# Third layer norm's row statistics taken tile by tile inside the cross attention, and the experts' biases split later in the routing

## Chip, cores and metric

One NeuronCore of one Trainium2 chip. The metric is the device time of one launch in microseconds; the kernel before has a median of 1250.81 us over 3 runs (1246.38 to 1252.05).

## What is computed

A pre-norm decoder layer on x of 16 x 256 tokens with 128 features (4,096 tokens, 32 tiles of 128):

```python
x = x + attn(layernorm(x))            # delta-rule attention, two FIR branches, gate
x = x + xattn(layernorm(x), ctx_768)  # 16 heads of 64, 64 keys per batch
x = x + ffn(layernorm(x))             # 8 experts, top 2 of them for each token

def _layernorm(x, axis=-1, eps=1e-05):
    m = jnp.mean(x, axis=axis, keepdims=True)
    v = jnp.var(x, axis=axis, keepdims=True)
    return (x - m) / jnp.sqrt(v + eps)
# ffn, for the normalised tokens xf
logits = xf @ gate_w
top_w, top_idx = jax.lax.top_k(logits, TOP_K)
h = jax.nn.gelu(jnp.einsum('td,edf->tef', xf, w1) + b1, approximate=False)
y = jnp.einsum('tef,efd->ted', h, w2) + b2
out = jnp.einsum('ted,te->td', y, combine)
```

The change touches the third norm, between the cross attention and the feed-forward, and the preparation of b1 and b2.

## The kernel before

Each stage is a block of hand-written engine programs that talk through semaphores. All engines meet at a barrier when a block ends (in the trace: line 1865 for the cross attention's), so nothing of the next block starts before the last instruction of the one before. Nothing is scheduled by a tool: an engine does its instructions in the order in which its function writes them.

**Cross attention** (`cross_attention`, from line 1854). After its weights are prepared, a loop runs over turns; turn i handles tile i of 128 tokens. The work of one tile runs from engine to engine: PE computes scores, DVE takes the rows' maxima (L2016) and subtracts them (L2018), ACT takes the exponentials (L1971), DVE sums them (L2009) and inverts the sums (L2011), POOL multiplies (L1940), PE transposes (L2092) into `turned`, ACT writes the transposed probabilities' high half (L1965), DVE the low half (L2024), PE multiplies with the values, and DVE adds the result to the token tile (L2001, `add`). Several tiles are in flight: within turn i DVE does the sums of tile i+1, the maxima of tile i+2, the add of tile i-1 and the low half of tile i, in this order. Into most turns PE and ACT also fit the preparation of the next keys or values (L2116, L1962, L1968), which the dictionary `prepare_at` places; the last turns have fewer of them.

**Sparse feed-forward** (`sparse_experts`, from line 2128). POOL first fills constants, the last of them `one_hot` (L2276), and then raises `constants`. SP fetches the gate weights and b1 and b2. ACT splits b1 and b2 into fp16 halves (L2317, L2318) once they are loaded and `constants` is raised, then waits for `var_ready`. DVE takes, for 32 tiles, the sums (L2366, `bn_stats`) and then the means and variances (L2369, `bn_aggr`), and raises `var_ready`; ACT takes the root (L2320), DVE inverts it (L2373) and forms the shift (L2375). Then the tiles are normalised, the groups of four in turn by DVE (L2381, even groups) and ACT (L2325, odd ones). PE transposes group after group (L2538), ACT copies each out of PSUM (L2334) and writes the fp16 high half of the rows (L2336), POOL the low half (L2282), and PE multiplies with the gate (L2529), one group behind. After its last normalisation DVE forms the low half of b1 and b2 (L2387). With all logits ready, DVE picks two experts for each token (L2394 to L2413), PE counts the places (L2546, L2550), DVE turns them into block lists (L2416 to L2482, with POOL and ACT tagging, L2289 and L2343), and the loop over 71 blocks of 128 rows follows: gather, two matrix products, scatter. A last pass adds the two experts' rows to x.

The matmuls of the block loop wait for `b_low`, so the split of the biases has to be done by then, and not before.

Of the kernel before, what the change touches and what calls it, by code (L numbers as in the profile page):

```python
# [5 lines left out]
F32 = mybir.dt.float32  # L6
F16 = mybir.dt.float16
I32 = mybir.dt.int32
ALU = mybir.AluOpType
ACT = mybir.ActivationFunctionType  # L10
AX = mybir.AxisListType

P = 128
B, L, D = 16, 256, 128
TILES = B * L // P
H, DH = 4, 32
C = 32
# [6 lines left out]
E, F = 8, 512  # L24
# [58 lines left out]
class Shared:  # L83
# [128 lines left out]
    def hold_experts(self, nc, ctx):  # L212
        self.expert_w = ctx.enter_context(nc.sbuf_tensor("expert_w", [P, E, 4, F], F16))

    def fetch_split_experts(self, sp):
# [1638 lines left out]
def cross_attention(nc, g, w):  # L1854
# [9 lines left out]
    WS = 64.0  # L1864
    with ExitStack() as ctx:
        sb = lambda n, s, d: ctx.enter_context(nc.sbuf_tensor(n, s, d))
        sem = lambda n: g.semaphore(nc, n)
# [24 lines left out]
        p_ready, pt_ready, pt_hi, pt_lo = sem("xa_p_ready"), sem("xa_pt_ready"), sem("xa_pt_hi"), sem("xa_pt_lo")  # L1892
        pv_ready, added = sem("xa_pv_ready"), sem("xa_added")
        block = ctx.enter_context(nc.Block())

# [80 lines left out]
        def _(dve):  # L1976
            step = Chain(dve, dve_steps)
# [21 lines left out]
            def add(i):  # L1999
                dve.wait_ge(pv_ready, i + 1)  # L2000
                nc.vector.scalar_tensor_tensor(out=g.x[:, i, :], in0=score[i % 2][:, 0:D], scalar=1 / WS,  # L2001
                                               in1=g.x[:, i, :], op0=ALU.mult, op1=ALU.add).then_inc(added, 1)

            dve.wait_ge(bias_added, 4)
            for i in TURNS:
# [16 lines left out]
                if i >= 0:  # L2022
                    dve.wait_ge(pt_hi, i + 1)
                    nc.vector.tensor_tensor(pt16[:, 1], turned[:], pt16[:, 0], ALU.subtract).then_inc(pt_lo, 1)  # L2024
            add(TILES - 1)
            dve.wait_ge(added, TILES)

# [100 lines left out]
def sparse_experts(nc, g, w):  # L2128
# [9 lines left out]
    with ExitStack() as ctx:  # L2138
# [12 lines left out]

        stats = sb("fstats", [P, TILES, 6], F32)
        mean_var = sb("fmean_var", [P, TILES, 2], F32)
        rstd = sb("frstd", [P, TILES], F32)
# [57 lines left out]
        b_high, b_low = sem("ff_b_high"), sem("ff_b_low")  # L2212
        var_ready, root_ready, scales_ready = sem("ff_var_ready"), sem("ff_root_ready"), sem("ff_scales_ready")
        normed = (sem("ff_normed_even"), sem("ff_normed_odd"))
# [98 lines left out]
        def _(act):  # L2313
            act.wait_ge(loaded, 16 * 5)
            act.wait_ge(constants, 1)
            for dst, spare_dst, src in ((b1h, b1_high, b1), (b2h, b2_high, b2)):
                nc.scalar.activation(dst[0:E], src[0:E], ACT.Copy, scale=WS).then_inc(b_high, 1)  # L2317
                nc.scalar.activation(spare_dst[C:C + E], src[C:C + E], ACT.Copy, scale=WS).then_inc(b_high, 1)  # L2318
            act.wait_ge(var_ready, 1)
            nc.scalar.activation(rstd[:], mean_var[:, :, 1], ACT.Sqrt, bias=g.eps5[:]).then_inc(root_ready, 1)  # L2320
# [9 lines left out]
            for i in range(GROUPS):  # L2330
                if i % 2 == 0 and i + 3 < GROUPS:
                    normalise(i + 3)
                act.wait_ge(turned, i + 1)
                nc.scalar.activation(xt[:, i % 2], pt[i % 2][:], ACT.Copy).then_inc(xt_ready, 1)  # L2334
                act.wait_ge(normed[i % 2], i // 2 + 1)
                nc.scalar.activation(rows[:, group(i), 0], xn[:, group(i)], ACT.Copy).then_inc(rows_high, 1)  # L2336
            act.wait_ge(gap_ready, 1)
            nc.scalar.activation(max2[:], max2[:], ACT.Exp).then_inc(exp_ready, 1)
# [24 lines left out]
        def _(dve):  # L2363
            step = Chain(dve, dve_steps)
            for t in range(TILES):
                step(nc.vector.bn_stats(stats[:, t, :], g.x[:, t, :]))  # L2366
            step.settle()
            for t in range(TILES):
                step(nc.vector.bn_aggr(mean_var[:, t, :], stats[:, t, :]))  # L2369
            step.settle()  # L2370
            dve.sem_inc(var_ready, 1)
            dve.wait_ge(root_ready, 1)
# [6 lines left out]
            for i in range(0, GROUPS, 2):  # L2379
# [3 lines left out]
                last.then_inc(normed[0], 1)  # L2383
            dve.wait_ge(b_high, 4)
            dve.wait_ge(constants, 1)
            for dst, high, src in ((b1h, b1_high, b1), (b2h, b2_high, b2)):
                nc.vector.scalar_tensor_tensor(out=dst[C:C + E], in0=src[C:C + E], scalar=WS, in1=high[C:C + E],  # L2387
                                               op0=ALU.mult, op1=ALU.subtract).then_inc(b_low, 1)

            wide = lambda a: a[:].unsqueeze(2).to_broadcast([P, TILES, E])  # L2390
            flat = lambda a: a.rearrange("p t e -> p (t e)")

            def pick(one, values, largest):
# [9 lines left out]
                step.settle()  # L2403

            dve.wait_ge(logits_ready, 1)
            logits = pl[:, 0:TILES * E]
# [6 lines left out]
            nc.vector.tensor_tensor(max2[:], max2[:], max1[:], ALU.subtract).then_inc(gap_ready, 1)  # L2413

            dve.wait_ge(places_ready, 1)
            step(nc.vector.tensor_scalar(blocks_int[:], places[:, TILES * E:TILES * E + E], float(P - 1), None, ALU.add))  # L2416
# [256 lines left out]
```

## Time and profile before

| | |
|---|---|
| three runs | 1246.38, 1250.81, 1252.05 us; median 1250.81 |
| the profiled execution: its own time | 1243.24 us |
| its span, first to last instruction | 1241.5 us |
| mean granted TensorE clock | 0.817 of 2.4 GHz |
| busy: PE, PE weight loads, DVE, ACT, POOL | 68%, 49%, 67%, 50%, 31% of the span |
| cross attention's turns | about 736 to 954 us |
| from the barrier to the last gate product | 954 to 986 us |
| picks, places, lists | 986 to 1025 us |
| loop over blocks, last pass | 1025 to 1241 us |

Times in the rows are microseconds from the start of the span. A timeline row gives the start, the length, the engine, the line, the operation, output and input tiles, their shape and the count; in square brackets stand the engine's idle time before it and what ended that. Where a row counts several instructions its length runs from the first's start to the last's end, and consecutive instructions of an engine overlap a little.

### The profile page before, as it was taken

The page shows a single profiled execution, that of the slowest core. Times are in us where ns is not written, and L with a number is a line of the kernel's source. Part 1 is how long each engine was busy: PE and PEld are TensorE (multiplying, and loading weights), DVE is VectorE, ACT ScalarE, POOL GpSimd, SP SyncE. Part 2 cuts the span into 40 slices and gives each one's busy share as a digit, 9 for nine tenths or more (in the row PEclk, how much of TensorE's full clock was granted, in tenths as well). Part 3 has the DMA queues.
Part 4 walks back from the last instruction along what each step waited for, and adds up shares of the span by engine and source line. Part 5 has one row for each costly group of instructions (what it writes and reads, how often), then busy time and mean ns, then how long its engine had stood idle before and what let it go on. Part 6 is the DMA issues. An engine that isn't in the chain of part 4 may idle for free. (4 is left out here: it accounts for less than half of the span.)

```text
span 1241.5 us, 29349 instructions
## 1 busy us (share of the span) xinstructions
PE 846.7 (68%) x10618; PEld 613.3 (49%) x10618; DVE 835.0 (67%) x1900; ACT 616.8 (50%) x1143; POOL 386.9 (31%) x429
## 2 busy tenths in 40 slices
PE   3895664455763489956733568999984737988980
PEld 2553443344553246635623445666653626666660
DVE  6446768869988644654899638878886484555555
ACT  4565342166767843347742545566553524444443
POOL 0233547312000012430000213223332356777771
PEclk9996556579895589978867569999997558999996
DMA  7110000022210366630000200000000201111117
GB/s 215 58 68 18 0 1 0 1 99 84 97 60 1 130 205 229 225 97 16 1 1 0 107 29 1 1 2 1 1 1 2 68 0 44 53 51 52 51 53 211
DMA packets 63669, 72.48 MB, mean 58 GB/s; under 512 B 7192, under 2 KB 52272, under 8 KB 63072
## 3 DMA queue, kind: packets, MB, share of 16 engines
q1 hardware_dynamic: 59040, 61.98, 15.1%
q0 software_dynamic: 4544, 9.32, 2.5%
q8 instruction: 60, 0.98, 0.3%
q14 instruction: 25, 0.20, 0.0%
HBM read 43.36 MB, written 13.24 MB: 46 GB/s over the span
## 5 line engine op out<-in xcount | busy, mean ns | idle before, releaser
L1940 POOL TENSOR_TENSOR xes<-xes,xrs 128x1024 f32<-128x1024 f32 x32 | 60.8, 1902 | 166.7 <-DVE xrs L2011 166.7
L2348 ACT ACTIVATE fh<-ff 128x512 f32<-128x512 f32 x71 | 42.4, 597 | 103.0 <-PE ff L80 101.9
L2309 POOL DMA_INDIRECT ff_y<-fys,fto_row x71 | 74.6, 1051 | 25.6 <-issue 17.7
L2296 POOL DMA_INDIRECT fxg<-ff_rows,ffrom_row x71 | 69.0, 972 | 25.7 <-issue 20.1
L2507 DVE COPY fys<-ff 128x128 f32<-128x128 f32 x71 | 20.7, 291 | 71.3 <-PE ff L2598 71.3
L80 PE MATMUL ff<-fxb,expert_w 128*128 128x128 f16 x284 | 65.0, 229 | 0.0
L78 PE MATMUL ff<-fxb,expert_w 128*128 128x128 f16 x284 | 65.0, 229 | 0.0
L2582 PE MATMUL ff<-fone_hot,fb1h 128*128 x284 | 63.4, 223 | 1.0
L79 PE MATMUL ff<-fxb,expert_w 128*128 128x128 f16 x284 | 62.8, 221 | 0.0
L1097 ACT ACTIVATE wide_tt<-s_tt 32x256 f16<-32x256 f16 x128 | 53.0, 414 | 7.6 <-POOL wide_ak L1003 5.7
L1397 ACT ACTIVATE fir_rows_out<-fir_acc 128x323 f32<-128x323 f32 x64 | 28.0, 441 | 57.2 <-PE fir_acc L1418 56.8
L78 PE MATMUL xscore<-xvw,xpt 128*128 128x128 f16 x256 | 46.4, 224 | 14.0 <-DVE xpt L2024 14.0
L1433 PE MATMUL fir<-fir_pick,fir_rows_out 128*128 128x64 f32 x256 | 55.7, 299 | 0.0
L2594 PE MATMUL ff<-expert_w,fh 128*128 x284 | 55.0, 275 | 0.9 <-DVE fh L2493 0.7
L2009 DVE TENSOR_REDUCE xmx<-xes 128x16 f32<-128x1024 f32 x32 | 39.0, 1219 | 23.1 <-ACT xes L1971 23.1
L2024 DVE TENSOR_TENSOR xpt<-xturned,xpt 128x1024 f16<-128x1024 f32 x32 | 39.2, 1224 | 22.2 <-ACT xpt L1965 22.2
L2493 DVE TENSOR_TENSOR fh<-fh 128x512 f16<-128x512 f32 x71 | 48.6, 685 | 3.1 <-ACT fh L2353 3.1
L2596 PE MATMUL ff<-expert_w,fh 128*128 x284 | 50.7, 219 | 0.0
L1433 PEld LDWEIGHTS fir<-fir_pick,fir_rows_out 128*128 128x128 f32 x256 | 38.1, 188 | 23.5 <-issue 15.7
L2016 DVE TENSOR_REDUCE xmx<-xscore 128x16 f32<-128x1024 f32 x32 | 37.2, 1162 | 14.9 <-PE xscore L80 14.9
L1928 POOL TENSOR_SCALAR xminus_ident<-ident 128x128 f16<-128x128 f32 x1 | 0.5, 530 | 148.8 <-POOLq L246 148.8
L1167 DVE COPY wide_ak<-s_ak 32x512 f16<-32x512 f16 x128 | 42.9, 335 | 5.6 <-POOL wide_ak L1003 4.2
(490 smaller groups left out, 3543.4 us busy)
## 6 DMA issues: line engine op xcount, KB each, us to landing
toep<-fir_rows SPq DMA_DIRECT2D x32, 646.0 KB, 3.9
expert_halves<-expert_half SPq DMA_DIRECT2D x8, 512.0 KB, 2.6
s_vb<-vb SPq DMA_DIRECT2D x16, 256.0 KB, 2.3
s_ak<-ak SPq DMA_DIRECT2D x16, 256.0 KB, 2.3
wide_ak<-arena SPq DMA_DIRECT2D x16, 256.0 KB, 2.3
expert_w<-expert_halves SPq DMA_DIRECT2D x4, 1024.0 KB, 8.5
arena<-ff_y SPq DMA_DIRECT2D x8, 512.0 KB, 7.2
x_tok<-in_x SPq DMA_DIRECT2D x4, 512.0 KB, 5.1
```

Source lines behind the costliest of these rows:

```text
L78: bass_tensor.matmul(out, ah, bh, start=start, stop=False, **kw)
L79: bass_tensor.matmul(out, ah, bl, start=False, stop=False, **kw)
L80: return bass_tensor.matmul(out, al, bh, start=False, stop=stop, **kw)
L1097: last = nc.scalar.activation(wide_tt[rows, k, :, :, c, :].rearrange("p a h n -> p (a h) n"), s_tt[rows, q, k].rearrange("p a h n -> p (a ...
L1433: nc.tensor.matmul(out, from_rows[:, 0:P], pick[:].rearrange("p c t -> p (c t)"), start=True, stop=False, skip_group_check=True)
L1940: nc.gpsimd.tensor_tensor(heads(es, i), heads(es, i), rs[:, i % DEEP].unsqueeze(2).to_broadcast([P, XH, SKV]), ALU.mult).then_inc(p_ready, 1)
L2296: nc.gpsimd.indirect_dma_start(xg[:, b % XBUF], None, rows_store.ap(), bass.IndirectOffsetOnAxis(from_row[:, b:b + 1], axis=0)).then_inc(g ...
L2309: nc.gpsimd.indirect_dma_start(y_store.ap(), bass.IndirectOffsetOnAxis(to_row[:, b:b + 1], axis=0), ys[:, b % YBUF], None).then_inc(scatte ...
L2493: nc.vector.tensor_tensor(h16[:, b % HBUF, 1], h32[:, b % 2], h16[:, b % HBUF, 0], ALU.subtract).then_inc(h_low, 1)
L2582: nc.tensor.matmul(out, b1h[:, cols], one_hot[:, at].rearrange("p e n -> p (e n)"), start=True, stop=False)
L2594: nc.tensor.matmul(py[b % 2][:, 0:2 * D], h16[:, b % HBUF, 0, c], w2[:, 2 * c * D:2 * c * D + 2 * D], start=c == 0, stop=False, skip_group ...
L2596: nc.tensor.matmul(out, h16[:, b % HBUF, 1, c], w2[:, 2 * c * D:2 * c * D + D], start=False, stop=False, skip_group_check=True)
```

## The change

`row_sums` and `mean_var` become tensors of the outer scope. Inside the cross attention's turns, behind the low half of tile i, DVE takes the sums of tile i-2 (from turn 2 on) and the means of tile i-3 (from turn 3 on); what is left of them follows the last add. The block of the feed-forward starts with the root. The split of the biases moves on ACT from the block's start to behind the last group's rows, and on DVE from behind the normalisation to behind the picks.

```diff
     def hold_experts(self, nc, ctx):
+        self.row_sums = ctx.enter_context(nc.sbuf_tensor("row_sums", [P, TILES, 6], F32))
+        self.mean_var = ctx.enter_context(nc.sbuf_tensor("mean_var", [P, TILES, 2], F32))
...
+            def sum_rows(i):
+                dve.wait_ge(added, i + 1)
+                nc.vector.bn_stats(g.row_sums[:, i, :], g.x[:, i, :]).then_inc(rows_summed, 1)
+
+            def mean_of_rows(i):
+                dve.wait_ge(rows_summed, i + 1)
+                nc.vector.bn_aggr(g.mean_var[:, i, :], g.row_sums[:, i, :]).then_inc(rows_known, 1)
...
+                if i >= 2:
+                    sum_rows(i - 2)
+                if i >= 3:
+                    mean_of_rows(i - 3)
             add(TILES - 1)
-            dve.wait_ge(added, TILES)
+            sum_rows(TILES - 2)
+            sum_rows(TILES - 1)
+            for i in range(TILES - 3, TILES):
+                mean_of_rows(i)
+            dve.wait_ge(rows_known, TILES)
...
         @block.scalar
         def _(act):
-            act.wait_ge(loaded, 16 * 5)
-            act.wait_ge(constants, 1)
-            for dst, spare_dst, src in ((b1h, b1_high, b1), (b2h, b2_high, b2)):
-                nc.scalar.activation(dst[0:E], src[0:E], ACT.Copy, scale=WS).then_inc(b_high, 1)
-                nc.scalar.activation(spare_dst[C:C + E], src[C:C + E], ACT.Copy, scale=WS).then_inc(b_high, 1)
-            act.wait_ge(var_ready, 1)
             nc.scalar.activation(rstd[:], mean_var[:, :, 1], ACT.Sqrt, bias=g.eps5[:]).then_inc(root_ready, 1)
...
                 nc.scalar.activation(rows[:, group(i), 0], xn[:, group(i)], ACT.Copy).then_inc(rows_high, 1)
+            act.wait_ge(loaded, 16 * 5)
+            act.wait_ge(constants, 1)
+            for dst, spare_dst, src in ((b1h, b1_high, b1), (b2h, b2_high, b2)):
+                nc.scalar.activation(dst[0:E], src[0:E], ACT.Copy, scale=WS).then_inc(b_high, 1)
+                nc.scalar.activation(spare_dst[C:C + E], src[C:C + E], ACT.Copy, scale=WS).then_inc(b_high, 1)
             act.wait_ge(gap_ready, 1)
...
         @block.vector
         def _(dve):
-            for t in range(TILES):
-                step(nc.vector.bn_stats(stats[:, t, :], g.x[:, t, :]))
-            step.settle()
-            for t in range(TILES):
-                step(nc.vector.bn_aggr(mean_var[:, t, :], stats[:, t, :]))
-            step.settle()
-            dve.sem_inc(var_ready, 1)
             dve.wait_ge(root_ready, 1)
...
-            dve.wait_ge(b_high, 4)
-            dve.wait_ge(constants, 1)
-            for dst, high, src in ((b1h, b1_high, b1), (b2h, b2_high, b2)):
-                nc.vector.scalar_tensor_tensor(...).then_inc(b_low, 1)
...
+            dve.wait_ge(constants, 1)
             dve.wait_ge(logits_ready, 1)
...
             nc.vector.tensor_tensor(max2[:], max2[:], max1[:], ALU.subtract).then_inc(gap_ready, 1)
 
+            dve.wait_ge(b_high, 4)
+            for dst, high, src in ((b1h, b1_high, b1), (b2h, b2_high, b2)):
+                nc.vector.scalar_tensor_tensor(...).then_inc(b_low, 1)
             dve.wait_ge(places_ready, 1)
```

The order of DVE's instructions across the end of the cross attention, before. The names: `xpt` is the halves of the transposed probabilities, `xmx` and `xrs` the rows' maxima or sums and their inverses, `x_tok` the tokens.

```order
L2009 TENSOR_REDUCE xmx<-xes 128x16
L2011 RECIPROCAL xrs<-xmx 128x16
L2001 SCALAR_TENSOR_TENSOR x_tok<-xscore,x_tok 128x128
L2024 TENSOR_TENSOR xpt<-xturned,xpt 128x1024
L2001 SCALAR_TENSOR_TENSOR x_tok<-xscore,x_tok 128x128
L2024 TENSOR_TENSOR xpt<-xturned,xpt 128x1024
L2001 SCALAR_TENSOR_TENSOR x_tok<-xscore,x_tok 128x128
L1865 UNCONDITIONAL_BRANCH
L2362 UNCONDITIONAL_BRANCH
L2366 BN_STATS fstats<-x_tok 128x6 x32
L2369 BN_AGGR fmean_var<-fstats 128x2 x32
L2373 RECIPROCAL frstd<-frstd 128x32
```

The same place of the changed kernel, from the last turn on (its line 2035 is line 2024 of before, 2004 is 2001):

```order
L2004 SCALAR_TENSOR_TENSOR x_tok<-xscore,x_tok 128x128
L2035 TENSOR_TENSOR xpt<-xturned,xpt 128x1024
L2009 BN_STATS row_sums<-x_tok 128x6
L2013 BN_AGGR mean_var<-row_sums 128x2
L2004 SCALAR_TENSOR_TENSOR x_tok<-xscore,x_tok 128x128
L2009 BN_STATS row_sums<-x_tok 128x6 x2
L2013 BN_AGGR mean_var<-row_sums 128x2 x3
L1867 UNCONDITIONAL_BRANCH
L2379 UNCONDITIONAL_BRANCH
L2383 RECIPROCAL frstd<-frstd 128x32
L2385 SCALAR_TENSOR_TENSOR fshift<-mean_var,frstd 128x32
L2391 TENSOR_SCALAR fxn<-x_tok,mean_var,frstd 128x128 x16
```

Sixty-four instructions left the place behind the barrier. Five of them now stand between the last add and the barrier, and the others are in the turns, a pair in each turn behind the low half.

ACT at the start of the feed-forward, before:

```order
L1965 ACTIVATE xpt<-xturned 128x1024 x2
L1865 UNCONDITIONAL_BRANCH
L2312 UNCONDITIONAL_BRANCH
L2317 ACTIVATE fb1h<-fb 8x512
L2318 ACTIVATE fb_high<-fb 8x512
L2317 ACTIVATE fb2h<-fb 8x128
L2318 ACTIVATE fb_high<-fb 8x128
L2320 ACT_TABLE_LOAD
L2320 ACTIVATE frstd<-fmean_var,eps 128x32
L2325 ACTIVATE fxn<-x_tok,fshift,frstd 128x128 x8
```

And in the changed kernel:

```order
L1968 ACTIVATE xpt<-xturned 128x1024 x2
L1867 UNCONDITIONAL_BRANCH
L2330 UNCONDITIONAL_BRANCH
L2332 ACT_TABLE_LOAD
L2332 ACTIVATE frstd<-mean_var,eps 128x32
L2337 ACTIVATE fxn<-x_tok,fshift,frstd 128x128 x8
```

The four copies of the biases left this place, and the load of the root's table is the first thing that ACT does behind the barrier.

## Rows read from the trace of the kernel before

**Rows 1.** Chain that ended last, 900 to 1064 us: start, length, what
```profile
962.82 0.33 ACT frstd L2320
963.17 0.36 DVE frstd L2373
963.56 0.20 DVE fshift L2375
...
967.56 1.88 PE ff L2529 x8
969.44 0.95 PE ff L2538 x4
970.38 1.51 PE ff L2529 x8
```

**Rows 2.** Timeline of all engines around the barrier, 953 to 965 us
```profile
953.35 0.29 DVE L2001 SCALAR_TENSOR_TENSOR x_tok<-xscore,x_tok 128x128 f32<-128x128 f32 x1 [2.34 <-PE xscore L80]
...
954.15 0.30 POOL L2259 MEMSET frank<- 128x1 f32 x8 [10.19 <-POOLq L1865]
...
956.78 1.89 POOL L2276 TENSOR_TENSOR fone_hot<-ident 128x1024 f16<-128x1024 f32 x1
...
960.78 1.28 ACT L2320 ACT_TABLE_LOAD   x1
...
963.91 1.63 DVE L2381 TENSOR_SCALAR fxn<-x_tok,fmean_var,frstd 128x128 f32<-128x128 f32 x6 [0.16 <-DVE fshift L2375]
...
965.18 0.45 PE L2538 MATMUL ff<-ident,fxn 128*128 128x128 f32 x1 [11.87 <-DVE fxn L2381]
```

**Rows 3.** DVE's groups of instructions by line: count, total busy, mean ns, idle before
```profile
L2366 DVE BATCH_NORM_STATS2 fstats<-x_tok 128x6 f32<-128x128 f32 x32 | 6.3, 274 | 0.5 <-PEq L1865 0.5
...
L2369 DVE BATCH_NORM_AGGREGATE fmean_var<-fstats 128x2 f32<-128x6 f32 x32 | 2.2, 151 | 0.0
```

**Rows 4.** DVE's timeline in two usual turns of the cross attention
```profile
867.37 1.23 DVE L2024 TENSOR_TENSOR xpt<-xturned,xpt 128x1024 f16<-128x1024 f32 x1 [0.25 <-ACT xpt L1965]
869.23 1.22 DVE L2009 TENSOR_REDUCE xmx<-xes 128x16 f32<-128x1024 f32 x1 [0.63 <-ACT xes L1971]
...
874.16 1.23 DVE L2024 TENSOR_TENSOR xpt<-xturned,xpt 128x1024 f16<-128x1024 f32 x1 [0.89 <-ACT xpt L1965]
```

**Rows 5.** DVE's timeline in a late turn without an idle time
```profile
919.90 1.21 DVE L2009 TENSOR_REDUCE xmx<-xes 128x16 f32<-128x1024 f32 x1
```

**Rows 6.** Timeline of all engines in the same turn, 921 to 924 us
```profile
921.48 1.90 POOL L1940 TENSOR_TENSOR xes<-xes,xrs 128x1024 f32<-128x1024 f32 x1 [3.18 <-DVE xrs L2011]
...
923.60 0.53 PEld L2092 LDWEIGHTS xturned<-ident,xes 128*128 128x128 f32 x5 [0.41 <-POOL xes L1940]
```

**Rows 7.** Timelines: DVE's copies and scalings beside POOL's memsets, two places
```profile
301.57 7.58 DVE L1167 COPY wide_ak<-s_ak 32x512 f16<-32x512 f16 x3
302.09 6.92 POOL L1006 MEMSET ak<- 128x8192 f16 x1 [45.64 <-DMA s_ak<-ak]
...
551.47 0.52 POOL L1514 MEMSET m_pad<- 128x512 f32 x1 [2.77 <-POOLq L1275]
...
551.66 0.47 DVE L1599 TENSOR_SCALAR m<-m 4x128 f32<-4x128 f32 x1
```

**Rows 8.** Stretches: length, busy PE, PEld, DVE, ACT, POOL, PEclk, DMA share, GB/s
```profile
957.00:957.20 0.20, 0.00 (x0) 0.00 (x0) 0.20 (x2) 0.00 (x0) 0.20 (x1) 0.50 0.01 3
...
974.00:976.00 2.00, 2.00 (x11) 2.00 (x12) 0.00 (x0) 2.00 (x6) 1.16 (x1) 0.50 0.36 103
```

**Rows 9.** Timelines of DVE and ACT, 940 to 1020 us: biases, exponential, places
```profile
968.14 1.66 DVE L2387 SCALAR_TENSOR_TENSOR fb1h<-fb,fb_high 8x512 f16<-8x512 f32 x1
...
995.45 0.17 DVE L2416 TENSOR_SCALAR fblocks_int<-ff 128x8 int32<-128x8 f32 x1 [4.00 <-PE ff L2550]
...
983.82 1.28 ACT L2338 ACT_TABLE_LOAD   x1
991.49 0.23 ACT L2338 ACTIVATE fmax<-fmax 128x32 f32<-128x32 f32 x1 [6.38 <-DVE fmax L2413]
```

More of the change, by code:

```diff
@@ L1893, in cross_attention @@
         pv_ready, added = sem("xa_pv_ready"), sem("xa_added")
+        rows_summed, rows_known = sem("xa_rows_summed"), sem("xa_rows_known")
         block = ctx.enter_context(nc.Block())
@@ L2150, in sparse_experts @@
         one_hot = sb("fone_hot", [P, E, P], F16)
-        stats = sb("fstats", [P, TILES, 6], F32)
-        mean_var = sb("fmean_var", [P, TILES, 2], F32)
+        mean_var = g.mean_var
         rstd = sb("frstd", [P, TILES], F32)
@@ L2212, in sparse_experts @@
         b_high, b_low = sem("ff_b_high"), sem("ff_b_low")
-        var_ready, root_ready, scales_ready = sem("ff_var_ready"), sem("ff_root_ready"), sem("ff_scales_ready")
+        root_ready, scales_ready = sem("ff_root_ready"), sem("ff_scales_ready")
         normed = (sem("ff_normed_even"), sem("ff_normed_odd"))
@@ L2383, in _ @@
                 last.then_inc(normed[0], 1)
-            dve.wait_ge(b_high, 4)
-            dve.wait_ge(constants, 1)
-            for dst, high, src in ((b1h, b1_high, b1), (b2h, b2_high, b2)):
-                nc.vector.scalar_tensor_tensor(out=dst[C:C + E], in0=src[C:C + E], scalar=WS, in1=high[C:C + E],
-                                               op0=ALU.mult, op1=ALU.subtract).then_inc(b_low, 1)
             wide = lambda a: a[:].unsqueeze(2).to_broadcast([P, TILES, E])
@@ L2413, in _ @@
             nc.vector.tensor_tensor(max2[:], max2[:], max1[:], ALU.subtract).then_inc(gap_ready, 1)
+            dve.wait_ge(b_high, 4)
+            for dst, high, src in ((b1h, b1_high, b1), (b2h, b2_high, b2)):
+                nc.vector.scalar_tensor_tensor(out=dst[C:C + E], in0=src[C:C + E], scalar=WS, in1=high[C:C + E],
+                                               op0=ALU.mult, op1=ALU.subtract).then_inc(b_low, 1)
             dve.wait_ge(places_ready, 1)
```

## The prediction, made before the changed kernel ran

> **What bounds the kernel here.** I read the chain that ended last first, because the place in question lies behind a barrier. Between 954 and 986 us the chain runs through the statistics, the root, the first normalised tiles and then PE, without a gap of more than a few tenths [rows 1]. The timeline around the barrier says what the other engines do meanwhile [rows 2]. The last add ends at 953.35 + 0.29 = 953.64, the barrier releases at 954.15, so the exit costs 0.51 us. From the release to the root it is 962.82 - 954.15 = 8.67 us, in which PE does nothing: it had been idle for 11.87 us when its first transpose started. DVE fills these 8.67 us with 32 sums in 6.3 us and 32 means in 2.2 us [rows 3]. ACT copies the biases and loads the root's table inside this time, so neither costs anything now.
>
> Inside the cross attention I looked for room on DVE, in the timelines. In a usual turn DVE waits 0.63 us for the exponentials after the low half of a tile, and again 0.25 us or, in every other turn, 0.89 us before the next low half [rows 4]. A pair placed between the two has 0.63 us that nobody misses and 0.25 us more before the low half is late. Two late turns, both without a preparation of keys or values, have no such idle time: L2009 starts at once [rows 5].
>
> **The change, part by part.**
>
> *A. The stretch from the release to the root.* All 64 instructions go away. What is late next is the table: the load is now ACT's first instruction behind the barrier, it takes 1.28 us [rows 2], and I allow 0.05 us around it. The stretch becomes 1.33 us instead of 8.67: -7.34 us.
>
> *B. Five instructions between the last add and the barrier.* The sums of tile 30 need nothing new. The sums of tile 31 wait for the add, and the means of tile 31 wait for these sums. A dependent step on DVE starts about 0.04 us after the one before has ended (963.17 + 0.36 to 963.56, [rows 1]). So the path grows by 0.27 + 0.15 [rows 3] + 2 x 0.04 = +0.50 us. It is 0.42 if the waits are free and 0.65 if the other three means push as well (3 x 2.2/32 = 0.2, half of it hidden under the sums).
>
> *C. The pairs in the turns.* Back to back, one sum takes 6.3/32 = 0.20 us and one mean 2.2/32 = 0.07 us [rows 3], and neither waits for anything of its own turn: together 0.27 us, at most 0.27 + 0.15 = 0.42 us if they don't overlap. Both are less than the 0.63 us of the usual turn, so there the cost is nothing. It is the wait for the exponentials that hides them, and if that cover went, 0.25 us would still be there. In the two tight turns the pair delays the sums, their inverse and POOL's multiplication. POOL ends at 921.48 + 1.90 = 923.38 and the transposes start at 923.60 [rows 6]. If some 0.08 us of that is the way of a semaphore, 0.14 us are slack, and 0.27 - 0.14 = 0.13 us remain, twice: +0.26 us. Ends: nothing, and 2 x 0.42 = 0.84 us.
>
> *D. POOL's constants now lie beside the first normalisation.* POOL's last constant, one_hot, starts 956.78 - 954.15 = 2.63 us behind the release and takes 1.89 us, so until 4.52 us. Before, DVE did sums then. Now DVE's first normalisation comes 1.33 + (963.91 - 962.82) = 2.42 us behind the release, and group 0 (four tiles, 0.26 to 0.27 us apart, [rows 2]) would be done at 3.55 us. Twice the trace shows an operation of this family held beside POOL [rows 7]: of DVE's copies that had begun at 301.57, one stood until the memset that POOL began at 302.09 was over (309.01; DVE's row ends at 309.15), so POOL gets in between two instructions of a row; and a scaling of 4 rows by 128 took 0.47 us, until 552.13, where the memset ended at 551.99. By these rows the second tile of group 0 stands until 4.52 + 0.10 us, and the fourth is done at 5.14 instead of 3.55 us: 1.6 us late. Not all of it reaches the end. Today PE has 967.56 - 962.82 = 4.74 us from the root to the first gate product, which waits for ACT's copy, and that product's group takes 1.88 instead of the usual 1.51 us [rows 1]; the next transposes start 969.44 - 962.82 = 6.62 us behind the root, 7.95 us behind the release. With the late group 0 PE starts at 5.28, has transposed two groups at 5.28 + 2 x 0.95 = 7.18 [rows 1], goes on at once with a gate group at the usual 1.51, and reaches the same point at 8.7: +0.75 us. Ends: nothing, and 1.9 us. I take 0.75 because both held operations are of DVE's one-input kind, as L2381 is.
>
> The Trainium skill ("SBUF — State Buffer", "Who interferes with whom") names `tensor_scalar` among the operations that can hold the port pair shared with GpSimd, and says that the one that comes first keeps it for its whole instruction. By that rule the sum is the one that I give; were L2381 outside such a mode, it would be the first rival's.
>
> *E. The biases, moved.* Behind the last rows ACT's four copies push the exponential's table, which is loaded at 983.82, to a later time; but ACT idles for 6.38 us between that load and the exponential at 991.49 [rows 9], several times what four copies of 8 rows take (today all four lie between POOL's last constant, 956.78 + 1.89, and the table's load at 960.78, so in 2.1 us, [rows 2]). Nothing. DVE's two splits, of which the longer takes 1.66 us, come in front of the 4.00 us for which DVE waits for PE's counts [rows 9]. Even 2 x 1.66 = 3.3 us fits, and beside an idle POOL they should be shorter. Nothing again; if PE's counts came early by more than 0.7 us, the rest would show. At the old place DVE had nothing to do behind them, so leaving it gains nothing. PE also waits for the gate weights: the small DMAs had their last traffic by 957.2 us [rows 8], 3.05 us behind the release, and PE wants them at 3.7 us at the earliest. No SP or POOL instruction moves.
>
> **Sum.** -7.34 + 0.50 + 0.26 + 0.75 = -5.8 us. All later steps hang on the logits one behind the other, so I let them shift as they are. The profiled execution would go from 1243.24 to 1237.4 us. It is itself 7.6 us faster than the median of the three runs, so the prediction is made from the median: 1250.81 - 5.8 = **1245.0 us**, 0.47% less. A measurement of this kernel tells about 0.5% (6.25 us) from no change; the forecast lies just inside.
>
> **Rivals.**
>
> 1. *one_hot holds nobody.* L2381 takes its two factors from memory, unlike the held scalings, and DVE's 32 sums, partly beside POOL's constants, took 0.20 us each all the same [rows 3]. Then D is nothing: -6.6 us, 1244.2 us, just over the 0.5%. Chance 0.22.
>
> 2. *The clock comes back earlier.* PE's idle time shrinks from 11.87 us to about 5. In the stretch from 964 to 986 us the granted clock is 0.50, 1.2 GHz [rows 8], and PE is its bound. At 2.4 GHz up to half of its 20 us would go, until ACT's two copies a group bound it: about 8 us more, -14 us, 1237 us. Against it: the clock was at 0.50 for 20 us of full work there, and had fallen before the idle time. Chance 0.06.
>
> 3. *The table is loaded before the release.* Then ACT's first instruction hides and A is 1.3 us larger, of which the gate weights' arrival takes some: -7 us, 1243.8 us. The order of instructions speaks against it. Chance 0.04.
>
> 4. *The pairs lengthen the turns: slower.* If the two instructions with their waits took longer than 0.63 + 0.25 = 0.88 us on DVE, each of some 30 turns would grow by the excess. From 1.08 us a pair the gain of -6.1 us without C is gone, and at 1.3 us it is 30 x 0.42 = 12.6 us against 6.1: +6.5 us, 1257 us. Against it stand the single durations of 0.27 and 0.15 us [rows 3] and that both waits are for things done a turn ago. Chance 0.06.
>
> 5. *The gain is given back later.* The loop over blocks is a contest of PE, POOL's indirect DMAs and the clock's rise at its start, and may begin in a worse phase; 3 us back leave -3, 1248 us. That the biases' splits stick out by up to 2 us belongs here. Chance 0.12.
>
> **Numbers.** My forecast has 0.50. Over 0.5% faster: rivals 1 to 3 for the greater part and two fifths of the forecast, because it lies 0.4 us from the bound and the runs shown scatter by more: 0.42. Within 0.5%: 0.51. Slower: 0.07. The terms' ends give -7.3 (D and C nothing, B 0.42) to -4.0 us (B 0.65, C 0.84, D 1.9), so 1243.5 to 1246.8 us; with rival 5 and the scatter of the medians (three runs over 5.7 us) the range is 1238 to 1250 us, which leaves out rival 4 and rival 2 in its full size.
>
> **What would show it.** In the changed kernel's profile: the root 1.3 to 1.4 us behind the release; L2009 and L2013 in the turns inside the 0.63 us, with turns as long as now (874.16 - 867.37 = 6.8 us, [rows 4]); one of group 0's four normalisations stretched to over 1.5 us beside one_hot; PE's first transpose about 5.3 us behind the release, with a clock of 0.50; DVE still idle before the places. It would be wrong if turns grew, if the first transpose came at 3.7 us, or if PE ran at 2.4 GHz before the picks.

## The result

The changed kernel takes 1243.23 us, the median of 12 runs (1240.28 to 1245.74); the kernel before took 1249.66 us beside it (12 runs, 1244.91 to 1252.27). The two medians are 6.4 us apart, the means of the same runs (1248.68 and 1243.55) 5.1 us. The ratio, which goes by all the runs and not by the two medians, is 0.9959, with a 95% interval of 0.9942 to 0.9976: 5.1 us less, 0.41%. The forecast was 5.8 us less, 0.47%. Both ratios are inside the 0.5% that stand for no change here, though the interval leaves out a gain of nothing. One of e4's ten runs below was slow (1266.72 us at a granted clock of 0.725): its median counts it, its ratio does not.

The profiled executions alone would mislead: 1243.24 us before, 1243.27 us after, with the same span of 1241.5 us. The one of before lay 6.4 us under its median. What made it so short is taken apart below.

### The profile page after: what moved, and what is told of

The parts are those of the page before. It is cut to its first block and busy times, and to the rows that moved or that the text cites. A ratio compares the mean times of both kernels' runs of the same rounds, so it can differ in the third digit from the quotient of the medians.

```text
span 1241.5 us, 29348 instructions
## 1 busy us (share of the span) xinstructions
PE 850.7 (69%) x10618; PEld 615.4 (50%) x10618; DVE 837.5 (67%) x1900; ACT 616.8 (50%) x1143; POOL 389.0 (31%) x429
## 5 line engine op out<-in xcount | busy, mean ns | idle before, releaser
L78 PE MATMUL xscore<-xvw,xpt 128*128 128x128 f16 x256 | 47.2, 226 | 14.0 <-DVE xpt L2035 14.0
L80 PE MATMUL xscore<-xvw,xpt 128*128 128x128 f16 x256 | 47.0, 226 | 0.0
```

Of the source, the lines that this page charges most:

```text
L78: bass_tensor.matmul(out, ah, bh, start=start, stop=False, **kw)
L80: return bass_tensor.matmul(out, al, bh, start=False, stop=stop, **kw)
```

## The profile after

The chain that ended last, 900 to 1064 us (start, length, what), where [rows 1] stood before:

```profile
957.73 1.28 ACT L2332
960.13 2.73 DVE fxn L2391 x4
962.99 1.94 PE ff L2547 x8
964.93 1.71 PE ff L2538 x8
967.59 1.51 PE ff L2538 x8
```

The statistics are gone from the chain. It now goes from the table's load over the normalisations of group 0 to PE: two groups of transposes (1.94 us), a gate group, and from there on the pattern of before. The third group's transposes start at 964.93 + 1.71 = 966.64.

The timeline of all engines around the barrier, as in [rows 2] (start, length, engine, line, operation, count, idle time ahead of it):

```profile
956.32 0.29 DVE L2004 SCALAR_TENSOR_TENSOR x_tok<-xscore,x_tok 128x128 f32<-128x128 f32 x1 [2.14 <-PE xscore L80]
956.52 0.48 DVE L2009 BATCH_NORM_STATS2 row_sums<-x_tok 128x6 f32<-128x128 f32 x2
956.92 0.30 DVE L2013 BATCH_NORM_AGGREGATE mean_var<-row_sums 128x2 f32<-128x6 f32 x3
...
957.73 0.30 POOL L2277 MEMSET frank<- 128x1 f32 x8 [10.88 <-POOLq L1867]
957.73 1.28 ACT L2332 ACT_TABLE_LOAD   x1 [5.09 <-PEq L1867]
...
959.02 0.32 ACT L2332 ACTIVATE frstd<-mean_var,eps 128x32 f32<-128x32 f32 x1
...
960.13 7.62 DVE L2391 TENSOR_SCALAR fxn<-x_tok,mean_var,frstd 128x128 f32<-128x128 f32 x16 [0.17 <-DVE fshift L2385]
...
960.36 1.89 POOL L2294 TENSOR_TENSOR fone_hot<-ident 128x1024 f16<-128x1024 f32 x1
962.96 1.57 PEld L2547 LDWEIGHTS ff<-ident,fxn 128*128 128x128 f32 x8 [6.95 <-issue]
962.99 1.94 PE L2547 MATMUL ff<-ident,fxn 128*128 128x128 f32 x8 [6.71 <-DVE fxn L2391]
```

Behind the last add, DVE's five instructions end at 957.22, and the barrier releases at 957.73. The root starts 1.29 us behind the release. POOL begins `one_hot` at 960.36, 0.23 us behind DVE's first normalisation. The four normalisations that had been 0.26 to 0.27 us apart [rows 2] take 2.73 us together, so group 0 is ready at 962.86: the second of them started at 960.39, and took 1.94 us.

DVE in a usual turn, the place of [rows 4]:

```profile
868.58 1.23 DVE L2035 TENSOR_TENSOR xpt<-xturned,xpt 128x1024 f16<-128x1024 f32 x1 [0.25 <-ACT xpt L1968]
869.72 0.28 DVE L2009 BATCH_NORM_STATS2 row_sums<-x_tok 128x6 f32<-128x128 f32 x1
869.92 0.17 DVE L2013 BATCH_NORM_AGGREGATE mean_var<-row_sums 128x2 f32<-128x6 f32 x1
870.44 1.22 DVE L2020 TENSOR_REDUCE xmx<-xes 128x16 f32<-128x1024 f32 x1 [0.35 <-ACT xes L1974]
...
875.37 1.23 DVE L2035 TENSOR_TENSOR xpt<-xturned,xpt 128x1024 f16<-128x1024 f32 x1 [0.89 <-ACT xpt L1968]
```

The pair lies in the wait for the exponentials. That wait shrank from 0.63 to 0.35 us. The waits of 0.25 and 0.89 us ahead of the low halves, and the turn itself (875.37 - 868.58 = 6.79 us), are what they were.

DVE between the picks and the places, where the biases' splits are now (before, 1.66 us for the longer and an idle time of 4.00 us, [rows 9]):

```profile
988.76 0.68 DVE L2422 SCALAR_TENSOR_TENSOR fb1h<-fb,fb_high 8x512 f16<-8x512 f32 x1
989.37 0.27 DVE L2422 SCALAR_TENSOR_TENSOR fb2h<-fb,fb_high 8x128 f16<-8x128 f32 x1
992.51 0.17 DVE L2425 TENSOR_SCALAR fblocks_int<-ff 128x8 int32<-128x8 f32 x1 [2.87 <-PE ff L2559]
```

DVE still waits 2.87 us for PE's counts.

## Why the two profiled executions are equally long

| stretch, us | before | after | difference |
|---|---|---|---|
| start to the release | 954.15 | 957.73 | +3.58 |
| release to the third group's transposes | 15.29 | 8.91 | -6.38 |
| from there to the first gather of the loop | 56.01 | 55.87 | -0.14 |
| first gather to the end of the span | 216.05 | 218.99 | +2.94 |

The first line is the surprise. From the start of the last add to the release it is 0.80 us before (954.15 - 953.35, [rows 2]) and 1.41 after (957.73 - 956.32): +0.61, the five instructions. The add itself came 0.09 us later behind the last low half. From the first low half to the last it is 198.80 us before and 202.08 after. Nearly all of these 3.28 us lie in two turns: the first takes 8.38 instead of 6.77 us, and the one of tile 26 takes 8.68 instead of 7.02. The others agree to 0.02 us. (The last 0.4 us go the other way: the first low half came 0.40 us earlier after.)

The stretches around both, of after (length, then busy PE, PEld, DVE, ACT and POOL, then granted clock, DMA share, GB/s):

```profile
750.00:752.00 2.00, 0.14 (x3) 0.14 (x4) 2.00 (x3) 1.06 (x1) 0.32 (x1) 1.00 0.00 0
752.00:754.00 2.00, 2.00 (x26) 1.55 (x25) 1.97 (x3) 0.00 (x0) 0.62 (x1) 0.76 0.03 8
754.00:756.00 2.00, 2.00 (x10) 0.80 (x9) 1.80 (x3) 0.00 (x0) 1.28 (x1) 0.50 0.00 0
...
918.00:920.00 2.00, 0.00 (x0) 0.00 (x0) 1.97 (x4) 1.00 (x2) 1.52 (x1) 1.00 0.02 4
920.00:922.00 2.00, 1.78 (x5) 0.74 (x6) 2.00 (x5) 0.96 (x1) 0.00 (x0) 0.58 0.00 0
```

TensorE was nearly idle in the first and the fourth stretch, and the clock then fell to 0.50 (1.2 GHz) for some microseconds. In the profile of before TensorE was as idle there, and the clock stayed at 1.00:

```profile
750.00:752.00 2.00, 0.06 (x1) 0.00 (x0) 2.00 (x2) 0.90 (x1) 0.71 (x1) 1.00 0.00 0
752.00:754.00 2.00, 1.74 (x26) 1.54 (x27) 1.97 (x4) 0.16 (x1) 0.23 (x1) 1.00 0.04 8
```

The fall does not need the change. The kernel before, profiled twice more (runs e11 and e12 below), has both long turns: 8.39 and 8.69 us in one, 9.34 and 8.68 in the other, where tile 28's is the second long one. Of the changed kernel's relatives, e2, e5, e6, e8, e9 and e10 have neither. The idle time itself is the same in every profile: PE does nothing for 2.20 us in turn 0 and for 2.37 us in tile 26's and in tile 28's turn, with or without the pairs (in e7, with four, 2.68 us in the last two), and the clock falls behind it or does not. It fell in four of the ten profiles with pairs in the turns and in two of the four without, which are too few to say whether the pairs change how often. The first stretches of e11, the kernel before unchanged:

```profile
750.00:752.00 2.00, 0.46 (x9) 0.47 (x10) 2.00 (x3) 1.06 (x1) 0.00 (x0) 1.00 0.00 0
752.00:754.00 2.00, 2.00 (x21) 1.34 (x19) 1.97 (x3) 0.00 (x0) 0.94 (x1) 0.68 0.04 8
754.00:756.00 2.00, 2.00 (x10) 0.91 (x9) 1.48 (x3) 0.00 (x0) 0.96 (x1) 0.50 0.00 0
```

So the profile of before was one of the lucky executions: the six profiled ones with a long turn have a mean granted clock of 0.810 to 0.814, the eight without one 0.815 to 0.825. The whole launches show the same two kinds: of e5's eight, five took 1237.7 to 1239.2 us at 0.815 or 0.816, and three 1243.0 to 1243.2 us at 0.812 or 0.813. The profile of before was lucky behind the place as well, for its loop of 216.05 us is the shortest of all 14 profiles (the others: 216.9 to 220.2). A pair of profiles whose ends are equal hid a gain of 6.38 - 0.61 = 5.8 us at the place itself. The stretch between two events of one place, not the end of the span, is what can be compared.

## The experiments

In the table, "gate end" is the end of the last gate group, counted from the release; the third group's transposes start where the chain has them, or, in e8, where it passes them by, where the timeline has the first of them. All times are us. The runs e1 to e4, e5 to e8 and e9 to e12 each had runs of the kernel before beside them (medians 1249.39, 1245.92 and 1250.34), which the ratios take.

| kernel | root | first transpose | third group's transposes | gate end | median | ratio, 95% interval |
|---|---|---|---|---|---|---|
| before | +8.67 | +11.03 | +15.29 | +31.73 | 1249.66 | |
| after | +1.29 | +5.26 | +8.91 | +25.35 | 1243.23 | 0.9959, 0.9942 to 0.9976 |
| e1 after again | +1.30 | +5.26 | +8.91 | +25.36 | 1243.31 | 0.9953, 0.9933 to 0.9972 |
| e2 sums only | +7.92 | +10.28 | +14.54 | +30.98 | 1246.23 | 0.9991, 0.9968 to 1.0014 |
| e3 biases only | +8.66 | +11.02 | +15.28 | +31.73 | 1246.81 | 0.9996, 0.9975 to 1.0017 |
| e4 one_hot early | +1.30 | +3.66 | +7.92 | +24.36 | 1241.99 | 0.9945, 0.9922 to 0.9967 |
| e5 table early | +0.02 | +2.93 | +6.64 | +23.08 | 1238.93 | 0.9933, 0.9907 to 0.9958 |
| e6 both early | +0.02 | +2.90 | +6.64 | +23.08 | 1240.42 | 0.9937, 0.9912 to 0.9962 |
| e7 four pairs a turn | +1.30 | +5.26 | +8.91 | +25.35 | 1246.31 | 0.9997, 0.9976 to 1.0018 |
| e8 warm clock | +1.30 | +5.26 | +7.5 | +22.86 | 1240.34 | 0.9933, 0.9909 to 0.9958 |
| e9 kept warm, 2 | +0.02 | +2.88 | +6.29 | +17.55 | 1236.60 | 0.9895, 0.9868 to 0.9921 |
| e10 kept warm, 4 | +0.02 | +2.87 | +6.71 | +20.23 | 1236.03 | 0.9905, 0.9877 to 0.9934 |

**e1, the changed kernel again.** No edit.

> The changed kernel once more, for another profile. In its first profile the barrier's release came 3.6 us later than before (957.73 against 954.15) where the prediction had 0.76: 1.6 us of it in turn 1, ahead of the first added instruction, and 1.66 us in turn 26, both with PE at a granted clock near 0.5 for some 3 us. Theory: these stretches fall by chance, so this profile has them in other turns or not at all, the usual turns are as long as before, and the ratio is again 0.994 to 0.998. Rival: the pairs make PE's clock fall, so turn 26 has its stretch at 0.5 again.

0.9953: the gain holds. Its profile has the same offsets and again a long first turn (9.34 us); the second long turn is tile 28's (8.68 us) and no longer tile 26's. That does not tell chance from the rival, by which the pairs make the clock fall; e11 and e12, which have no pairs, show that it falls without them.

**e2 and e3, one half of the change each.** e2 keeps the sums in the turns and puts the biases back:

```diff
         def _(act):
+            act.wait_ge(loaded, 16 * 5)
+            act.wait_ge(constants, 1)
+            for dst, spare_dst, src in ((b1h, b1_high, b1), (b2h, b2_high, b2)):
+                nc.scalar.activation(dst[0:E], ...).then_inc(b_high, 1)
...
             nc.scalar.activation(rstd[:], mean_var[:, :, 1], ACT.Sqrt, bias=g.eps5[:]).then_inc(root_ready, 1)
```

> Only the sums and means are moved; the biases' copies stand in front of the root on ACT as before. Theory: ACT waits for POOL's constants, 4.65 us behind the release, copies for 1.97 us and loads the table for 1.28 us, so the root starts 7.9 to 8.0 us behind the release instead of 8.67 (before) or 1.29 (changed). With +0.5 us ahead of the barrier nothing is gained: ratio 0.999 to 1.001. Rival: the biases' part matters little, and the ratio is that of the whole change, 0.996.

e3 is the kernel before with only the biases moved (ACT's four copies behind the last group's rows, DVE's splits behind the picks).

> Only the biases' splits are moved; the sums and means stay behind the barrier. Theory: the root waits for the means, 8.6 us behind the release, and DVE's two splits lie in the 4.0 us before the places, at 1.0 us together: ratio 1.000. Rival: the splits stick out behind the picks and cost 1 us or more.

Neither gains anything (0.9991 and 0.9996, both intervals hold 1). ACT's timeline in e2 shows why the sums alone are worth so little:

```profile
959.66 0.63 ACT L2335 ACTIVATE fb1h<-fb 8x512 f16<-8x512 f32 x1 [9.67 <-POOLq L2297]
960.31 0.63 ACT L2336 ACTIVATE fb_high<-fb 8x512 f16<-8x512 f32 x1
960.96 0.31 ACT L2335 ACTIVATE fb2h<-fb 8x128 f16<-8x128 f32 x1
961.30 0.31 ACT L2336 ACTIVATE fb_high<-fb 8x128 f16<-8x128 f32 x1
961.62 1.28 ACT L2337 ACT_TABLE_LOAD   x1
962.92 0.32 ACT L2337 ACTIVATE frstd<-mean_var,eps 128x32 f32<-128x32 f32 x1
```

The copies wait for POOL's constants, 4.66 us behind the release (955.00). Copies and table bring the root to +7.92 instead of +8.67, and the 0.61 us of the tail take most of these 0.75 us back. In e3 ACT loads the table at once and then waits 7.38 us for the statistics:

```profile
954.52 1.28 ACT L2315 ACT_TABLE_LOAD   x1 [4.33 <-PEq L1865]
963.18 0.32 ACT L2315 ACTIVATE frstd<-fmean_var,eps 128x32 f32<-128x32 f32 x1 [7.38 <-DVEq L2371]
```

Two chains of almost the same length ended at the root. Either alone saves what the other leaves, 0.75 us or nothing. Both together save 7.4 us of it.

**e4, `one_hot` early.** POOL builds it in the cross attention, ahead of its loop over the turns.

```diff
+            nc.gpsimd.tensor_tensor(g.one_hot[:], ...).then_inc(bias_added, 1)
             for i in range(TILES):
                 pool.wait_ge(recip_ready, i + 1)
...
-            step(nc.gpsimd.tensor_tensor(one_hot[:], ...))
```

> The changed kernel with POOL's one_hot built inside the cross attention. Theory of the shared port: group 0's four normalisations take 1.1 instead of 2.73 us, PE's first transpose starts 3.7 instead of 5.26 us behind the release, and PE reaches the third group's transposes 7.9 to 8.0 instead of 8.91 us behind it: 0.9 us gained against the changed kernel. Rival: the normalisations are slow for another reason (two factors from memory, POOL's memsets) and stay at 2.7 us.

DVE's sixteen normalisations now take 4.19 us from end to end, where after had 7.62. Of these 3.43 us the hold by `one_hot` is 1.60 (1.94 instead of 0.34 us for the second of them); the rest is the last two, which took 1.25 us each beside POOL's low halves (L2300), and no longer meet these. PE starts at +3.66 instead of +5.26, and the third group's transposes at +7.92 instead of +8.91: `one_hot` costs 0.99 us of the path. The medians (1241.99 and, for e1 beside it, 1243.31) agree with that, within their scatter.

**e5 and e6, the table early; both early.** A root of a spare column behind ACT's last copy of the cross attention brings the table in ahead of the barrier; e6 adds e4's edit.

```diff
+            nc.scalar.activation(g.spare_root[:], g.eps5[:], ACT.Sqrt)
 
         @block.vector
```

> The changed kernel with one root of a constant taken by ACT behind its last copy in the cross attention, so that the table is loaded in ACT's idle time ahead of the barrier. Theory: the root starts 0.1 instead of 1.29 us behind the release; the first normalisation comes 1.2 us behind it, done at 2.3 us before one_hot begins at 2.63 us, so the port holds none of group 0, and the third group's transposes start at 6.7 us instead of 8.91, unless the gate's DMAs (3.05 us and a bit) hold PE, which gives 7.4: 1.5 to 2.2 us gained against the changed kernel. Rival: the table is loaded again behind the barrier and nothing changes.

> Both: one_hot and the table early. Theory: once group 0 is done before one_hot would begin, one_hot's place gives nothing more than it alone: third group's transposes at 6.7 to 7.4 us behind the release, ratio to before 0.993 to 0.995. Rival: the two gains add up, 0.9 and 1.2 us.

The root starts 0.02 us behind the release. Of the 1.29 us won there and of `one_hot` the path gets 2.27 us together (8.91 to 6.64), in e5 as in e6. PE's first transposes wait for something else now:

```profile
960.16 1.97 PE L2549 MATMUL ff<-ident,fxn 128*128 128x128 f32 x8 [4.38 <-DMA fb<-in_L_ffn_b]
```

That is the last small transfer of the block, which SP issues behind the barrier and which lands 2.89 us behind the release. In e5, group 0 is normalised before POOL comes to `one_hot`, so e6 has nothing left to win.

**e7, four pairs a turn.** Each turn's pair is followed by three more sums and three more means into spare tensors.

```diff
                 if i >= 2:
                     sum_rows(i - 2)
+                    for k in range(3):
+                        nc.vector.bn_stats(g.more_sums[:, k, i - 2, :], g.x[:, i - 2, :])
                 if i >= 3:
                     mean_of_rows(i - 3)
+                    for k in range(3):
+                        nc.vector.bn_aggr(g.more_means[:, k, i - 3, :], g.row_sums[:, i - 3, :])
```

> The changed kernel with three more sums and three more means in each turn, into spare tensors that nobody reads, so that four of each follow the low half of a tile. Theory: a pair takes 0.27 us on DVE, four take 1.08 us, the cover of a usual turn is 0.63 + 0.25 = 0.88 us in the tighter of two turns and 0.63 + 0.89 in the other, so a couple of turns grows by about 0.2 us, 2 to 4 us over the stage with the tight turns at the end, and 1.0 us ahead of the barrier not at all. Rival: the cover is smaller, since a late inverse also delays POOL and the transposes: then each turn grows by up to 0.8 us, 24 us in all.

Two neighbouring turns take 6.99 + 6.15 us instead of 6.79 + 6.15. DVE in one of them has no idle time left:

```profile
870.32 0.28 DVE L2011 BATCH_NORM_STATS2 row_sums<-x_tok 128x6 f32<-128x128 f32 x1
870.52 0.66 DVE L2041 BATCH_NORM_STATS2 more_sums<-x_tok 128x6 f32<-128x128 f32 x3
871.10 0.16 DVE L2015 BATCH_NORM_AGGREGATE mean_var<-row_sums 128x2 f32<-128x6 f32 x1
871.18 0.28 DVE L2045 BATCH_NORM_AGGREGATE more_means<-row_sums 128x2 f32<-128x6 f32 x3
871.38 1.19 DVE L2022 TENSOR_REDUCE xmx<-xes 128x16 f32<-128x1024 f32 x1
```

First to last low half is 203.77 us, 4.96 more than e2's 198.81. Of it 1.34 is a turn with a fallen clock (8.36 instead of 7.02 us), and 0.7 lies in turns 29 and 30, where the eight transposes ran at the low clock too (1.91 us, 1.04 in e2). That leaves 2.9 us for the pairs: 0.2 us in each of eleven usual turns, 0.3 in each of the two of 5.82 us. The ratio shows no gain any more (0.9997), but its interval, from 0.9976, still holds the 2.9 us that these stretches leave of 5.8. So the cover is real and not deep: from the row, four pairs take 871.38 - 870.32 = 1.06 us of DVE's time, and that is 0.2 us a couple of turns too much.

The two tight turns, where DVE goes on without an idle time, are 7.02 us long in e2 as before, and tile 28's is so in e7 too, though four pairs make its sums start 1.06 us later. The rows of e7 there say why:

```profile
939.96 1.90 POOL L1945 TENSOR_TENSOR xes<-xes,xrs 128x1024 f32<-128x1024 f32 x1 [4.22 <-DVE xrs L2024]
941.04 1.09 PE L2117 MATMUL xturned<-ident,xes 128*128 128x128 f32 x8
```

PE transposes while POOL still multiplies (until 941.86). The transposes are of the tile before: in turn i DVE and POOL work on the probabilities of tile i+1, and PE transposes tile i. From the start of the low half ahead of them to these transposes it is 4.83 us in the profiles of before, e2 and e7, while POOL's multiplication ends after 4.61, 4.87 and 5.65 us.

**e8, a warm clock.** Twelve fp16 matmuls of 128 x 512, whose results nobody reads, ahead of PE's first wait in the feed-forward.

```diff
         def _(pe):
+            for k in range(12):
+                nc.tensor.matmul(bank[5][:, 0:N], g.ident16[:], g.xt_hi[:, 1:3, PAD:PAD + L], start=True, stop=True)
             pe.wait_ge(loaded, 16 * 5)
```

> The changed kernel with 12 matmuls of 128x512 fp16 issued by PE right behind the barrier, into a PSUM bank that is free, in the 5.3 us in which PE has no work. Theory of the prediction: the granted clock stays at 0.50 in the gate stretch (it was there 20 us under full work), and the third group's transposes are as late as without or later by what sticks out. Rival 2: the idle time is what keeps the clock low; with it filled, the clock goes to 1.00 and the stretch from the first transpose to the last gate product takes less than 15 instead of 20 us.

The clock rose, and then it fell again (columns as before):

```profile
958.00:960.00 2.00, 2.00 (x7) 0.68 (x5) 2.00 (x2) 2.00 (x6) 2.00 (x3) 0.61 0.00 0
960.00:962.00 2.00, 1.36 (x10) 0.86 (x8) 2.00 (x9) 1.59 (x5) 0.05 (x1) 1.00 0.00 0
...
966.00:968.00 2.00, 2.00 (x14) 2.00 (x13) 0.00 (x0) 2.00 (x6) 1.81 (x2) 0.60 0.47 134
968.00:970.00 2.00, 2.00 (x11) 2.00 (x11) 0.00 (x0) 1.65 (x4) 0.73 (x2) 0.50 0.54 154
```

From 966 us on, PE is busy without a gap, with fp32 transposes and gate products of 8 columns, and yet at 0.50. At 1.00, two groups of transposes took 1.07 instead of 1.94 us. Gate end: 2.49 us earlier than after. From the first transpose to the gate end it is 17.60 us, between the 20 us of the expectation's theory and the 15 of its rival. Ahead of the fall PE had also waited for ACT's copies, 0.25 and 0.70 us (busy 1.30 of the 2.00 us from 964 to 966); whether these waits had a part in it was not tried.

**e9 and e10, kept warm.** e6 with three such matmuls at the end of PE's cross attention, seven behind the barrier, and two (e9) or four (e10) behind each group's logits.

```diff
                 if i >= 1:
                     logits(i - 1)
+                warm(2)
```

> A version meant to beat both: the changed kernel with the table and one_hot early, three fp16 matmuls of 128x512 at the end of PE's cross attention, seven behind the barrier and two behind each group of transposes and gate products, all into PSUM banks that nobody reads. In e8 the clock went to 1.00 after 4 us of such matmuls and fell to 0.50 again 6.6 us later, with PE busy with fp32 transposes and gate products all the time. Theory: two fp16 matmuls a group keep it at 1.00, the stretch from PE's first transpose to the last gate product takes 12 to 14 us instead of 20 (ACT bounds it), and the ratio to before is 0.987 to 0.990. Rival: two a group are too few, the clock falls as in e8, and the ratio is 0.991 to 0.995.

> As e9 with four fp16 matmuls behind each group. Theory: if two are enough, this costs PE 8 x 2 x 0.22 = 3.5 us more, hidden in part by ACT, so it is as fast or up to 3 us slower than e9; if two are too few, this one keeps the clock and is the faster by some 5 us.

In e9 the clock is 1.00 in the whole stretch:

```profile
962.00:964.00 2.00, 2.00 (x18) 1.65 (x16) 0.00 (x0) 2.00 (x6) 1.07 (x1) 1.00 0.46 131
...
968.00:970.00 2.00, 2.00 (x19) 1.80 (x19) 0.00 (x0) 1.48 (x4) 2.00 (x2) 1.00 0.25 71
```

From the first transpose to the gate end it is 14.67 us, where after takes 20.09 and e10 17.36 (12 to 14 were expected of e9): two extra matmuls a group cost 0.45 us and pay for themselves, four cost 0.89. The medians do not tell e9 from e10 (0.9895 and 0.9905, over 6 runs each). By the stretch, e9 is the version to keep: it beats the kernel before by 1.05%, and the changed one too, whose interval (0.9942 to 0.9976) doesn't reach e9's (0.9868 to 0.9921).

**e11 and e12, the kernel before, profiled twice more.** No edit.

> The kernel before once more, for its profile alone. In the profiles so far, 3 of 8 kernels with sums in the turns show a turn near 26 or 28 that is 1.7 us longer at a clock near 0.5, and the same three a long turn 0, ahead of the first sum; the 2 without show none. Theory (chance): kernels without sums in the turns can show both stretches too; also the loop over blocks takes 217 us or more from the first gather to the end, where the first profile of before had 216.05. Rival: they never do.

> The same as e11, for a further profile: two draws say more than one on how often turn 0 and turns 26 to 29 are long in the kernel before.

The offsets of the third transposes repeat to 0.01 us (15.29 and 15.28), and both show the long turns and loops of 219.2 and 217.7 us.

## The prediction, step by step

- **A, -7.34 us: measured -7.38.** ACT's copies had to go as well as DVE's instructions, as e2 and e3 show. The Trainium skill ("ScalarE: Activation LUTs", "What ACT_TABLE_LOAD costs") gives 1283 ns for a load and another 1380 ns for a drain, 2.66 us a switch. This trace agrees with the load (1.28 us) and has no drain on the path: the root starts 1.29 us after the load began.
- **B, +0.50 us: measured +0.61**, inside the ends of 0.42 to 0.65. It is the release behind the last add, 1.41 instead of 0.80 us. The add ends at 956.61, the sums at 957.00 and the means at 957.22: 0.39 us for the last sum with its wait, where 0.31 was counted, and 0.22 for the last mean, where 0.19 was. So what pushes is mostly tile 30's sum, which stands ahead of tile 31's and which the prediction took as free. (It speaks of three other means; what it leaves out is one sum and two means. And 0.50 with half of 0.2 on top is 0.60, not 0.65.)
- **C, +0.26 us: mis-sized, measured 0.01.** The usual turns hide the pair, as forecast. The two tight turns hide it too: 7.02 us each in e2, as before. The step that failed is the reading of [rows 6]: POOL's end at 923.38 was taken for what lets the transposes start at 923.60, as the row's releaser says. The two belong to different tiles. In e2 POOL ends at 923.87 (921.97 + 1.90) and the transposes had begun at 923.83, and in e7 they begin 0.82 us ahead of POOL's end. So there were no 0.14 us of slack that the pair could exceed. What the pair pushed on DVE ended in its wait of 1.85 us ahead of the next low half, which became 1.59 in e2. What does set the transposes' start was not tried.
- **D, +0.75 us: mis-sized, measured +0.99.** `one_hot` does hold DVE, between two of the normalisations, and group 0 was done 5.13 us behind the release, where 5.14 was forecast. What was too small is the gate group behind it, which was set at 1.51 us and took 1.71. e4 shows cause and size by taking `one_hot` away. The rule of the Trainium skill ("SBUF — State Buffer", "Who interferes with whom") that `tensor_scalar` can hold or be held at the shared ports bears on this form too, with two factors from memory: four of them took 2.73 us beside POOL.
- **E, nothing: right.** e3 and the idle 2.87 us before the places say so.
- **Sum.** -7.38 + 0.61 + 0.01 + 0.99 = -5.8 us, the forecast. It is so close because errors cancel: B and D came out 0.35 us larger, C 0.25 us and A 0.04 us lower. The runs say -5.1 by their ratio, with an interval of 3.0 to 7.2 us (0.9976 and 0.9942 of 1249.66). One end of the terms was added up wrongly: with D and C nothing and B 0.42 it is -7.34 + 0.42 = -6.9 us, not -7.3, so 1243.9 us. The stated range, which is wider, does not hang on it.
- **Rival 1** (nobody is held) is refuted by the 2.73 us and by e4. **Rival 2** (the clock comes back) did not happen: 0.50 through the gate groups. Its reason was half right. The shorter idle time was not enough, as argued; but in e8 and e9 the clock rose, and in e9 stayed, once fp16 matmuls stood ahead of and among the transposes and gate products, which alone neither raised it (after) nor kept it (e8). With them the gain behind the first transpose is 5.4 us, less than the 8 us that the rival priced. **Rival 3** did not happen, and e5 made it happen: worth 2.27 us, not the 1.2 us that separate its -7 from the forecast, because it also gets group 0 past `one_hot`. **Rival 4** is refuted by the turns and by e7. In e7 a turn's pairs took 1.06 us and the runs' gain was gone, near the 1.08 us at which the rival put that point. That is in part chance: by the rival's count each of 30 turns would grow by 0.18 us, 5.4 in all, and the turns show 2.9, as in the usual part only every other one grew. **Rival 5** appears as chance only: the loops of 14 profiles run from 216.05 to 220.2 us, those of the kernel before alone from 216.05 to 219.2.

Not settled: what decides in which execution the clock falls after the idle stretches of turns 0 and 26. Profiles show that it does or does not, with the same program and the same idle time of PE. And it is not settled how much PE's waits for ACT had to do with the fall in e8.

## What to carry to other kernels

Before moving work off a barrier's far side, list every chain that ends at the first common step: here statistics and bias copies ended within 0.75 us of each other, and moving one alone gave nothing. Work placed in an engine's own wait costs nothing up to the wait's length; read it turn by turn, and where there is no wait, look for which tile the delayed result is and when it is wanted, before a releaser in a row is taken for the cause; then test it by multiplying the work. And what was hidden behind the removed stretch (a table load, a long GpSimd instruction, a small DMA) becomes the next wait, so move these with it. Where the change is worth half a per cent, compare stretches between events: the ends of two profiled executions differed by nothing while the place in question had lost 6.38 us.

## What the runs showed of the hardware

- TensorE at 1.2 GHz stayed there through 20 us of gapless fp32 transposes and 8-column products (after), and fell back to it during such work after twelve fp16 matmuls had raised it (e8). Two fp16 matmuls of 128 x 512 for each group kept it at 2.4 GHz (e9).
- The same program's clock falls, or not, behind the same idle time of PE (2.20 us in turn 0, 2.37 in turns 26 and 28), and the turn is then 1.3 to 2.6 us longer. That happened at turn 0, 26 or 28 in 6 of 14 profiles. It would account for a part of the 5 to 7 us by which runs of one kernel differ.
- `bn_stats` and `bn_aggr` on 128 x 128 fp32 take 0.20 and 0.07 us each back to back.
- Of four back-to-back `tensor_scalar` of 128 x 128 fp32 with two factors from memory, the one that began 0.03 us behind a GpSimd `tensor_tensor` took 1.94 instead of 0.34 us (after, e4).
